# Local-attention stacks: the straight rotary product reads PSUM, the square reads SBUF, and the five engines' calls are reordered

**Trace summary.** One profiled execution on the slowest core, in us unless ns is written; L12 is line 12 of the kernel. 1 busy time (PEld: TensorE's weight loads), 2 busy tenths in 40 slices (PEclk: granted clock), 3 DMA queues, 4 the chain that ended last, 5 costly groups with the idle time before them and its releaser, 6 DMA issues. The chain is left out here.

```text
span 1111.7 us, 25015 instructions; the slowest of 8 cores (1099.6 to 1111.7 us)
## 1 busy us (share of the span) xinstructions
PE 926.8 (83%) x7471; PEld 641.4 (58%) x7471; DVE 695.2 (63%) x1606; ACT 539.4 (49%) x1039; POOL 545.2 (49%) x499
## 2 busy tenths in 40 slices
PE   4999668898898988989889897687777788777898
PEld 3666435665565665655656555545664555556576
DVE  4755367878888788778887775283445555542333
ACT  0333155566666766667666673332214554542311
POOL 5000097976978779778797693113115435511000
PEclk9999787899999989999899998888667778988799
DMA  6300030325315214412431130160411102100000
GB/s 182 101 6 9 6 61 15 70 40 133 73 25 147 41 35 104 104 36 47 125 72 40 35 66 9 48 183 1 118 52 31 23 15 35 20 16 1 1 1 10
DMA packets 139205, 59.31 MB, mean 53 GB/s; under 512 B 122913, under 2 KB 135714, under 8 KB 137922
## 3 DMA queue, kind: packets, MB, share of 16 engines
q1 hardware_dynamic: 139074, 57.71, 22.6%
HBM read 29.90 MB, written 0.52 MB: 27 GB/s over the span
## 5 line engine op out<-in xcount | busy, mean ns | idle before, releaser
L455 POOL TENSOR_TENSOR lo_t<-lo_qc,lo_table 128x256 f32<-128x256 f32 x192 | 176.1, 938 | 113.3 <-ACT lo_qc L763 48.0
L438 POOL TENSOR_TENSOR lo_rn<-lo_ssq,lo_power 128x8 f32<-128x8 f32 x96 | 183.8, 1918 | 0.0
L926 PE MATMUL bank<-lo_wqkv,lo_hT 128*128 128x512 f32 x288 | 145.9, 611 | 5.4 <-ACT lo_hT L741 2.5
L572 DVE TENSOR_TENSOR lo_qr<-lo_t,lo_rn 128x512 f32<-128x512 f32 x96 | 96.2, 1002 | 42.7 <-POOL lo_rn L438 34.3
L943 PE MATMUL bank<-ident_sb,lo_qr 128*128 128x128 f32 x384 | 70.2, 313 | 35.0 <-DVE lo_hu L656 24.3
L943 PEld LDWEIGHTS bank<-ident_sb,lo_qr 128*128 128x128 f32 x384 | 48.3, 159 | 74.0 <-issue 73.6
L119 POOL MEMSET n_power<- 128x2 f32 x8 | 0.8, 101 | 181.0 <-POOLq L1226 101.2
L763 ACT ACTIVATE lo_qc<-bank 128x512 f32<-128x512 f32 x96 | 56.1, 598 | 42.1 <-PE bank L926 41.6
L551 DVE TENSOR_TENSOR lo_t<-lo_qc,lo_table 128x512 f32<-128x512 f32 x96 | 69.3, 722 | 8.9 <-ACT lo_qc L763 5.6
L790 ACT ACTIVATE lo_kbd<-bank 64x512 f32<-64x512 f32 x96 | 56.7, 591 | 31.9 <-PE bank L943 30.6
L65 PE MATMUL bank<-ident_sb 128*128 128x128 f32 x334 | 53.3, 328 | 15.7 <-PEq L2707 9.0
(11 more groups left out here) (344 smaller groups left out, 2044.4 us busy)
## 6 DMA issues: line engine op xcount, KB each, us to landing
lo_vw<-lo_vtok SPq DMA_DIRECT2D x180, 128.0 KB, 3.4
lo_wqkv<-in_lo_Wqkv_dram SPq DMA_DIRECT2D x6, 1536.0 KB, 8.0
rf_W<-in_rf_W_dram SPq DMA_DIRECT2D x2, 2048.0 KB, 13.3
lt_vw<-lt_vtok SPq DMA_DIRECT2D x28, 128.0 KB, 3.0
lo_wo<-in_lo_Wo_dram SPq DMA_DIRECT2D x6, 512.0 KB, 8.6
lo_w<-in_lo_W_dram SPq DMA_DIRECT2D x6, 341.0 KB, 4.1
lt_wqkv<-in_lt_Wqkv_dram SPq DMA_DIRECT2D x2, 768.0 KB, 7.6
lo_w<-in_lo_W_dram SPq DMA_DIRECT2D x6, 192.0 KB, 4.2
```

The costliest lines, as they stand in the source:

```text
L438: pool.tensor_tensor(out=rn[:, n % 4, :], in0=ssq[:, n % 4, :], in1=power[:], op=ALU.pow)\
L455: last = pool.tensor_tensor(out=dst[:, :, o:o + 32], in0=src[:, :, s:s + 32], in1=table[:, i // SEQ % 2, u // 2, row, o:o + 32].unsqueeze( ...
L572: dve.tensor_tensor(out=fresh(qr[:, n % 4, :], HD), in0=fresh(t1[:, n % TB, :], HD), in1=rn[:, n % 4, :].unsqueeze(2).to_broadcast([P, 8, ...
L926: pe.matmul(psum[bank][:], hT[:, i % 2, t * P:(t + 1) * P], wqkv[:, i // SEQ % 2, col:col + CW], start=True, stop=True).then_inc(qkv_ready ...
```

**Old kernel.**

- median of 3 runs: 1113.94 us (1107.63 to 1122.69)
- the profiled execution, span of its slowest core: 1111.7 us (cores: 1099.6 to 1111.7)
- PE busy: 926.8 us, 83%
- DVE busy: 695.2 us, 63%
- POOL busy: 545.2 us, 49%
- ACT busy: 539.4 us, 49%

**Computes.**

```python
q, k, v = jnp.split(x @ Wqkv, 3, -1)            # heads of 64 channels
q = l2norm(q) * qs;  k = l2norm(k) * ksc
q = q * cos * scale + rotate_half(q) * sin * scale
k = k * cos * inv + rotate_half(k) * sin * inv
sim = jnp.einsum('bhwie,bhwje->bhwij', q, look(k)) * QK_SCALE   # own window and the one before
attn = jax.nn.softmax(jnp.where(mask, -jnp.finfo(sim.dtype).max, sim), -1)
x = x + jnp.einsum('bhwij,bhwje->bhwie', attn, look(v)) @ Wo
h = layernorm(shift_tokens(x)) @ W1 + b1
a, gate = jnp.split(h, 2, -1)
x = x + a * gelu(gate) @ W2 + b2
```

**Modification.**

`straight` reads its input from the PSUM bank instead of the SBUF copy, still after the copy's semaphore; `square` reads the SBUF copy instead of the bank. A q or k bank is now given back by the end of `straight`. The wait of `copy_chunk` on `straight` four chunks back is dropped. The loops of all five compute queues have a new order: `divide` is split into its reciprocals and divisions, and the first chunks of iteration i + 1 are issued amid the attention of iteration i, ahead of where they stood. GpSimd's loop and the first parts of VectorE's and ScalarE's loops are left out below.

```diff
--- before.py
+++ after.py
@@ -547,8 +547,8 @@
                         dve.wait_ge(table_ready.sem, table_ready.done(i // SEQ))
                     dve.wait_ge(qr_ready.sem, qr_ready.done(i, n - TB))
                     dve.wait_ge(copied.sem, copied.done(i, qk[n]))
-                    row = 0 if what == "q" else 2
-                    dve.tensor_tensor(out=fresh(t1[:, n % TB, :], HD), in0=fresh(qc[:, n % 4, :], HD),
+                    row, c = 0 if what == "q" else 2, chunk_of[u, what]
+                    dve.tensor_tensor(out=fresh(t1[:, n % TB, :], HD), in0=fresh(psum[B_QKV[c % 2]][:], HD),
                                       in1=table[:, i // SEQ % 2, t, row, :].unsqueeze(1).to_broadcast([P, 8, HD]),
                                       op=ALU.mult).then_inc(t1_ready.sem, 1)
...
                     feed_scale(i - 1)
-                    scaled(i, 1, "k")
-                    straight(i, 2, "q")
-                    summed_q(i, 2)
+                    straight(i, 3, "q")
                     row_max(i, 0)
+                    scaled(i, 2, "k")
+                    straight(i, 3, "k")
                     subtract(i, 0)
                     squares(i, 3, "q")
-                    straight(i, 2, "k")
-                    floor(i, 2, "k")
-                    scaled(i, 2, "q")
+                    floor(i, 3, "q")
+                    feed_hidden(i - 1)
                     squares(i, 3, "k")
-                    floor(i, 3, "q")
+                    floor(i, 3, "k")
+                    add_feed(i - 1)
+                    summed_q(i, 3)
                     row_max(i, 1)
-                    straight(i, 3, "q")
                     subtract(i, 1)
-                    feed_hidden(i - 1)
-                    floor(i, 3, "k")
-                    summed_q(i, 3)
-                    scaled(i, 2, "k")
-                    straight(i, 3, "k")
+                    reciprocals(i, 0, 0)
...
+                    row_max(i, 2)
+                    subtract(i, 2)
+                    straight(i + 1, 0, "q")
+                    reciprocals(i, 1, 0)
+                    squares(i + 1, 0, "q")
+                    straight(i + 1, 0, "k")
+                    floor(i + 1, 0, "q")
+                    divided(i, 1, 0)
+                    squares(i + 1, 0, "k")
+                    summed_q(i + 1, 0)
+                    floor(i + 1, 0, "k")
+                    row_max(i, 3)
+                    reciprocals(i, 1, 1)
+                    subtract(i, 3)
+                    divided(i, 1, 1)
+                    scaled(i + 1, 0, "q")
+                    straight(i + 1, 1, "q")
...
@@ -757,7 +769,6 @@
                     else:
 
                         n = qk_of[u, what]
-                        act.wait_ge(t1_ready.sem, t1_ready.done(i, n - 4))
                         act.wait_ge(t2_ready.sem, t2_ready.done(i, n - 4))
                         act.wait_ge(qkv_ready.sem, qkv_ready.done(i, c))
                         act.activation(qc[:, n % 4, :], psum[B_QKV[c % 2]][:], ACT.Copy).then_inc(copied.sem, 1)
@@ -766,9 +777,10 @@
 
                     if not projects(i, u, what):
                         return
-                    n, c = qk_of[u, what], chunk_of[u, what]
+                    n = qk_of[u, what]
                     act.wait_ge(ssq_ready.sem, ssq_ready.done(i, n - 2))
-                    act.activation(sq[:, n % 2, :], psum[B_QKV[c % 2]][:], ACT.Square).then_inc(sq_ready.sem, 1)
+                    act.wait_ge(copied.sem, copied.done(i, qk[n]))
+                    act.activation(sq[:, n % 2, :], qc[:, n % 4, :], ACT.Square).then_inc(sq_ready.sem, 1)
 
...
                     copy_fhT(i - 1)
+                    copy_qk(i, 1, "k")
                     copy_chunk(i, 3, "v")
-                    copy_qk(i, 1, "k")
+                    gates(i - 1)
                     exponentials(i, 0)
-                    gates(i - 1)
+                    copy_qk(i, 2, "q")
                     copy_pT(i, 0)
+                    copy_qk(i, 2, "k")
+                    copy_hT(i + 1)
+                    exponentials(i, 1)
+                    copy_qk(i, 3, "q")
+                    copy_chunk(i + 1, 0, "q")
+                    copy_pT(i, 1)
...
@@ -928,7 +940,7 @@
                     if what == "v":
                         free[bank] = copied.sem, copied.done(i, c)
                     else:
-                        free[bank] = sq_ready.sem, sq_ready.done(i, qk_of[u, what])
+                        free[bank] = t1_ready.sem, t1_ready.done(i, qk_of[u, what])
 
                 def turn_qk(i, u, what):
                     if not projects(i, u, what):
@@ -1086,51 +1098,51 @@
                     free[B_DOWN] = zf_done.sem, zf_done.done(f)
 
                 for i in range(-1, N + 1):
+                    scores(i - 1, 2)
+                    turn_qk(i - 1, 3, "q")
+                    chunk(i, 0, "q")
+                    turn_p(i - 1, 1)
+                    chunk(i, 0, "k")
+                    turn_qk(i - 1, 3, "k")
+                    values(i - 1, 1)
+                    chunk(i, 0, "v")
+                    turn_o(i - 1, 0)
+                    scores(i - 1, 3)
+                    turn_p(i - 1, 2)
+                    chunk(i, 1, "q")
+                    chunk(i, 1, "k")
+                    values(i - 1, 2)
+                    turn_p(i - 1, 3)
+                    chunk(i, 1, "v")
+                    turn_o(i - 1, 1)
+                    values(i - 1, 3)
+                    turn_o(i - 1, 2)
+                    chunk(i, 2, "q")
+                    out_project(i - 1, 0)
+                    turn_qk(i, 0, "q")
+                    turn_o(i - 1, 3)
+                    chunk(i, 2, "k")
+                    out_project(i - 1, 1)
+                    shift_tokens(i - 1)
+                    chunk(i, 2, "v")
+                    turn_qk(i, 0, "k")
+                    chunk(i, 3, "q")
                     chunk(i, 3, "k")
                     turn_qk(i, 1, "q")
                     scores(i, 0)
                     turn_f(i - 1)
+                    turn_qk(i, 1, "k")
                     chunk(i, 3, "v")
-                    turn_qk(i, 1, "k")
                     hidden(i - 1, 0)
                     hidden(i - 1, 1)
                     hidden(i - 1, 2)
                     scores(i, 1)
+                    turn_qk(i, 2, "q")
+                    down(i - 1)
                     turn_p(i, 0)
+                    turn_qk(i, 2, "k")
                     values(i, 0)
-                    turn_qk(i, 2, "q")
-                    turn_p(i, 1)
-                    turn_qk(i, 2, "k")
-                    down(i - 1)
-                    turn_qk(i, 3, "q")
-                    scores(i, 2)
-                    turn_qk(i, 3, "k")
-                    values(i, 1)
-                    turn_o(i, 0)
                     turn_h(i + 1)
-                    scores(i, 3)
-                    chunk(i + 1, 0, "q")
-                    turn_p(i, 2)
-                    chunk(i + 1, 0, "k")
-                    values(i, 2)
-                    turn_p(i, 3)
-                    chunk(i + 1, 0, "v")
-                    chunk(i + 1, 1, "q")
-                    turn_o(i, 1)
-                    values(i, 3)
-                    turn_o(i, 2)
-                    chunk(i + 1, 1, "k")
-                    chunk(i + 1, 1, "v")
-                    turn_o(i, 3)
-                    turn_qk(i + 1, 0, "q")
-                    chunk(i + 1, 2, "q")
-                    out_project(i, 0)
-                    chunk(i + 1, 2, "k")
-                    out_project(i, 1)
-                    shift_tokens(i)
-                    chunk(i + 1, 2, "v")
-                    turn_qk(i + 1, 0, "k")
-                    chunk(i + 1, 3, "q")
```

More of the change, by code:

```diff
@@ L480, in _ @@
                 for i in range(-1, N + 1):
[L481 to L489, removed]
+                    summed_k(i, 2)
                     turn_half(i, 3, "q")
-                    norms(i, 2, "q")
-                    summed_k(i, 2)
-                    norms(i, 2, "k")
+                    turn_half(i, 3, "k")
                     norms(i, 3, "q")
-                    turn_half(i, 3, "k")
                     norms(i, 3, "k")
@@ L501, in _ @@
                     summed_k(i + 1, 0)
+                    norms(i + 1, 0, "k")
+                    turn_half(i + 1, 1, "q")
+                    norms(i + 1, 1, "q")
+                    turn_half(i + 1, 1, "k")
+                    norms(i + 1, 1, "k")
+                    summed_k(i + 1, 1)
+                    turn_half(i + 1, 2, "q")
+                    norms(i + 1, 2, "q")
+                    turn_half(i + 1, 2, "k")
+                    deviation(i)
+                    norms(i + 1, 2, "k")
             @block.vector
@@ L674, in _ @@
                 for i in range(-1, N + 1):
[L675 to L696, removed]
+                    straight(i, 1, "k")
+                    squares(i, 1, "k")
@@ L697, in _ @@
```

(85 more changed lines are left out.)

**Estimate beforehand.** TensorE's in-order stream was taken as the bound in the local stacks. From 1114 us, 14 us of gaps recovered in `lo` and 2 us in `lt` gave 1098 us, range 1070 to 1126.

**After the run.** Change in run time: -4.2%.

The changed kernel takes 1070.66 us (median of 4 runs); the runs of the kernel before have a median of 1115.57 us. The ratio is 0.9578, with a 95% interval of 0.9517 to 0.9639: faster, by about 45 us. The ratio leaves out executions in which one die ran slower at a lower clock, as one of the four did (1146.89 us). The profiled execution spans 1069.2 us, 42.5 less than before. The order that changed is that of four queues, TensorE's, VectorE's, ScalarE's and GpSimd's; in SyncE's no call moved.

A forecast was written before the change was run, and what follows sets the result against it.

The forecast's parts named there:

- What bounds the kernel: In `lo`, TensorE's in-order stream is tightest: busy 40.0 us of 46, with some 5 us of gaps per iteration.
- The term for the gaps: Under half of 3 us of other TensorE gaps recovered: 1.3 us x 11 = 14 us, and 2 us in `lt`.
- The wait for the gated product should stay: In `lo`, TensorE's wait for the gated hidden units, 24.3 us or 2.2 per iteration, remains.
- TensorE's busy time as a floor: In `lo`, no work leaves TensorE: 40 us per iteration is the floor, the whole prize about 55 us.
- The swap of operands removes nothing that binds: Projections waited only 2.5 us in all for squares holding a bank, so earlier release is worth nothing.
- the work of each engine stays the same: In the local stacks, no engine's amount of work changes; what can pay is the order.
- The way to the slower side: If VectorE's 34.3 us of norm waits reach TensorE through the banks: 1134 us; over 2% slower 0.16.

**Why the prediction had the direction right and the size too small.**

The forecast was 1098 us, 16 us less; the measured median is 1070.7, some 45 us less. The main cause is the new order of the calls. With that order and the old operands the kernel took 1079.9 us, 0.974 of the time before against 0.958 with the full change: more than half of the gain. In the stack `lo` it is the whole gain, as an iteration takes 42.2 us with the order alone, 42.4 with the full change and 45.3 before.

- *What bounds the kernel.* The forecast took TensorE's in-order stream as the tightest, because it had the highest busy time (40.0 of 46 us). This step failed. With TensorE's 2.2 us wait for the gated product in the kernel before filled by useless matmuls, the work behind it, slowed by the lower clock, was fast again, and an iteration still took 45.1 us. With only 2.0 us of GpSimd's sums taken away it fell to 43.3 to 43.8 us, though VectorE's work fell by about 1 us beside it. Before, the time came from a loop: GpSimd worked through the q and k of one iteration in 38.0 us with few breaks, and then waited 7.2 us, as its first input of the next was copied only after its last result had been scaled, turned and copied. The forecast saw in these waits only that the work came in one stretch, and it counted seven of them (48.0 us) and not the five that ended with the rotary tables (38.8 us). The Trainium skill (Perfetto Trace Analysis, "Identifying the Most-Contended Engine") says that matmul busy time is not a good measure of how close a kernel is to roofline, and judges TensorE's headroom by MFU and by the busy share of weight loads. Weight loads were busy 27.05 of those 46 us, so this trace agrees that TensorE had room.
- *The term for the gaps.* The forecast recovered 1.3 us per iteration of `lo` and 2 us in `lt`. Measured: 2.9 us per iteration, 31.9 us from the first to the last, and 16.0 us in `lt` (about 10 us on cores whose clock was not low there before). The new order starts the next iteration's q and k before the last k of this one is turned; GpSimd's long wait falls from 7.2 to mostly 5.2 us per iteration, its work from 35.6 to 31.6 us, and VectorE's wait for the norms from 34.3 to 1.6 us in all.
- *The wait for the gated product should stay.* It fell from 24.3 to 4.8 us, and TensorE's granted clock in `lo` rose from 0.95 to 1.00. The product now stands ahead of the row maximum in VectorE's queue. Put back behind it in the new order, an iteration took 46.1 us; moved forward alone in the old order, the gap only moved to the next turn (3.06 us) and the kernel was 0.8% slower. So the move is needed, but pays only with the other queues in step.
- *TensorE's busy time as a floor.* It was not fixed: a group of four turns behind the old gap took 1.08 us and now takes 0.63. By itself that was worth nothing before, as the run with the filled gap showed.
- *The swap of operands removes nothing that binds, and the work of each engine stays the same.* The first half is right in `lo` (42.2 against 42.4 us) and failed over the whole kernel: the swap adds 0.9 to 1.7%, and the traces show part of it in `lt` (34.0 to 32.7 us per iteration, at a higher granted clock). What carries it there was not isolated. The second half failed: the swap shortened GpSimd's work in `lo` from 33.3 to 31.6 us per iteration and VectorE's from 35.7 to 33.5, which bought nothing there.
- *The way to the slower side.* The forecast gave a chance to VectorE's waits for GpSimd's norms reaching TensorE through the banks that VectorE now frees. They did not: projections waited only 6.8 us in `lo` for the straight product.

What stays open: cutting GpSimd's sums in the changed kernel still gave 1.0 us per iteration, so its loop is loosened and not gone; and how much of the 2.9 us is the earlier start, and how much the shorter operations that the order alone brought (GpSimd's work from 35.6 to 33.3 us), was not separated. Moving only the first projections ahead made the kernel 1.2% slower: where the layer changes, GpSimd then waited 11.11 us for the tables, which stand late in VectorE's old order. So no single move was shown to open the loop, only the new order as a whole.

**What to carry to other kernels.**

The engine with the most busy time need not set the period of a pipelined loop. Follow the way from one engine's last operation of an iteration to its first of the next: if the wait between them is filled, without a break, by work that starts from that last operation, the engine's work and this way together may be the bound, and gaps elsewhere may be only its shadow. Cutting some work of one engine, or filling another's gap, tests this in one run each, as long as the work of the other engines stays the same. Here, in fixed queues, each call or few calls moved alone mostly moved the wait; the gain came when the neighbours on all four engines moved too.

**What the runs showed of the hardware.**

The same operation took different times in different surroundings. The order alone, with the same instructions, shortened GpSimd's power operation from 1922 to 1709 ns and lengthened its sum from 1267 to 1320 ns; the swapped operands shortened its half-turned product from 888 to 790 ns. The Trainium skill (GPSIMD Engine Reference, "1. Specifications") says that GpSimd shares its SBUF interfaces with VectorE and contends with VectorE instructions that have two SBUF inputs. The last pair of numbers agrees: by the swap VectorE's straight product, with one of its two inputs now in PSUM, has only one in SBUF.
